# Attention: features written to DRAM part by part and read back by SyncE; the first scores ahead of the first decays

**Trace summary.** The page is one execution under the profiler, slowest core; times in us unless marked ns, Lnnn a source line. Parts: engine busy times, 40 slices in busy tenths (PEclk is TensorE's granted clock), DMA queues, the critical chain, the costliest instruction groups (busy, mean ns, idle before and its releaser), DMA issues. The chain is left out here.

```text
span 1325.6 us, 25926 instructions
## 1 busy us (share of the span) xinstructions
PE 898.7 (68%) x9215; PEld 615.0 (46%) x9215; DVE 762.6 (58%) x1639; ACT 540.1 (41%) x1192; POOL 483.9 (37%) x529
## 2 busy tenths in 40 slices
PE   3669787786968665039973959975766783407993
PEld 2345363443536342027761348724655663106772
DVE  7466474756647476102227149999999999401223
ACT  4456564655646452024432630015555540104441
POOL 2343324333332330634441000007777770172442
PEclk9978686867868697569995979997798887758997
DMA  4240312404041204136643670000001100016665
GB/s 133 71 135 11 125 66 71 133 5 135 6 130 67 70 4 192 40 108 185 182 123 98 203 184 1 0 0 0 1 0 64 32 8 24 12 52 174 182 180 165
DMA packets 134916, 111.76 MB, mean 84 GB/s; under 512 B 27248, under 2 KB 120368, under 8 KB 134384
## 3 DMA queue, kind: packets, MB, share of 16 engines
q1 hardware_dynamic: 112368, 82.88, 21.8%
q10 hardware_dynamic: 17328, 16.98, 4.0%
q0 software_dynamic: 5120, 10.53, 2.4%
HBM read 64.80 MB, written 45.43 MB: 83 GB/s over the span
## 5 line engine op out<-in xcount | busy, mean ns | idle before, releaser
L623 DVE TENSOR_SCALAR a_mag<-a_pS 128x1024 int32<-128x1024 int32 (+1 forms) x192 | 178.3, 952 | 173.7 <-PE a_pS L830 171.9
L397 ACT ACTIVATE a_pw<-a_mag,a_eps_a 128x1024 f32<-128x1024 f32 (+1 forms) x192 | 175.1, 933 | 103.0 <-DVE a_mag L623 100.5
L285 POOL TENSOR_TENSOR a_pw<-a_pw,a_decay 128x256 f32<-128x256 f32 x128 | 96.4, 757 | 248.6 <-ACT a_pw L397 248.4
L1120 POOL DMA_INDIRECT ys_dram<-f_yo,f_who x96 | 92.2, 960 | 141.5 <-DVE f_yo L1320 124.8
L1308 DVE TENSOR_SCALAR f_ysT<-f_bY,f_b2s 128x256 f32<-128x256 f32 x48 | 23.2, 484 | 174.6 <-PE f_bY L1408 144.6
L830 PE MATMUL a_pS<-a_qf,a_kf 64*64 64x192 bf16 (+3 forms) x1536 | 116.8, 280 | 9.0 <-DVE a_mag L623 8.0
L1667 POOL TENSOR_TENSOR d_pb_p<-d_Q,d_s_sb 128x512 f32<-128x512 f32 x32 | 37.4, 1169 | 195.3 <-ACT d_s_sb L1767 195.3
L1163 ACT ACTIVATE f_hs<-f_bH,f_b1s 128x256 f32<-128x256 f32 x192 | 75.4, 475 | 67.0 <-PE f_bH L1398 41.9
L2140 PE MATMUL d_c<-d_pb_p,d_ident 128*128 128x256 f32 x256 | 72.9, 455 | 43.3 <-POOL d_pb_p L1673 43.3
L1388 PE MATMUL f_bA<-ident,f_xs 128*128 128x128 f32 x96 | 21.5, 307 | 115.7 <-DMA f_xs<-xs_dram 64.6
L862 PE MATMUL a_pOff<-a_pw,a_vo 128*18 128x64 f32 x3584 | 96.7, 243 | 0.0
(11 more groups left out here) (342 smaller groups left out, 1796.7 us busy)
## 6 DMA issues: line engine op xcount, KB each, us to landing
parts_scratch<-a_parts SPq DMA_DIRECT2D x32, 384.0 KB, 3.4
f_w1s<-in_L_ffn_w_dram SPq DMA_DIRECT2D x48, 256.0 KB
f_w2s<-in_L_ffn_w_dram SPq DMA_DIRECT2D x48, 256.0 KB
a_kf<-parts_scratch ACTq DMA_DIRECT2D x16, 512.0 KB, 5.5
a_qf<-parts_scratch ACTq DMA_DIRECT2D x16, 512.0 KB, 6.5
xs_dram<-blank SPq DMA_DIRECT2D x12, 516.0 KB, 5.2
f_xs<-xs_dram SPq DMA_DIRECT2D x48, 129.0 KB
parts_scratch<-a_parts SPq DMA_DIRECT2D x16, 256.0 KB, 3.7
```

The source lines that it names most:

```text
L285: pool.tensor_tensor(own, own, decay[:, k, m, hf:NP:2, :], ALU.mult)\
L397: act.activation(pw[:, n % 4, 0:N], mag[:, n % 3, 0:N], ACT.Square, bias=eps_a[:, 0:1])\
L623: dve.tensor_scalar(mag[:, n % 3, 0:2 * N].bitcast(I32).rearrange("p (l t) -> p l t", l=2), pS[:, 2 * (n % 2):2 * (n % 2) + 2, 0:N].bitcas ...
L1120: pool.indirect_dma_start(ys_dram[f][:, :], bass.IndirectOffsetOnAxis(ap=who[:, q, a:a + 1], axis=0), yo[:, q, a, :], None).then_inc(ys_ou ...
```

**Starting point.**

| | before |
|---|---|
| time, median of 3 runs | 1315.13 us (1314.65 to 1319.74) |
| the profiled execution's own time | 1327.44 us |
| its span in the profile | 1325.6 us |
| busy: TensorE, VectorE, ScalarE, GpSimd | 898.7, 762.6, 540.1, 483.9 us |
| idle of TensorE ahead of line 811, eight batches | 60.8 us |
| feature writes, from issue to landing | 3.4 us (384 KB), 3.7 us (256 KB) |
| feature reads, from issue to landing | 5.5 us (keys), 6.5 us (queries) |

**Reference program.**

```python
def attn_a(x, W):                       # x is layer-normalised before
    qkvgr = jnp.einsum('btc,oc->bto', x, W)
    q, k, v = qkvgr[..., :C], qkvgr[..., C:2*C], qkvgr[..., 2*C:3*C]
    log_g = jax.nn.log_sigmoid(qkvgr[..., 3*C:])
    log_G = jnp.cumsum(log_g, axis=1).transpose(0, 2, 1)
    Q, K, V = heads(q), heads(k), heads(v)
    S = jnp.einsum('bhtd,bhsd->bhts', Q, K)
    Tm = DEG * jnp.log(jnp.abs(S) + EPS) + jnp.log(scale)      # DEG = 2
    Z = Tm + log_G[..., :, None] - log_G[..., None, :]
    Z = jnp.where(mask, Z, -jnp.inf)                           # causal
    P = jnp.exp(Z - Z_rowmax)
    O = jnp.einsum('bhts,bhsd->bhtd', P, V)
    return O / jnp.sum(P, axis=-1)[..., None]

x = x + attn_a(layernorm(x), W_a)
x = x + experts(layernorm(x), ...)
x = x + delta_rule(layernorm(x), ...)
x = x + experts(layernorm(x), ...)
```

**Patch.** SyncE waits for one part after the other and issues its two writes (queries, keys) as soon as that part exists. When all six writes have landed, SyncE itself issues the four reads of the features; the function `fetch` of ScalarE, its two calls and its waits go. In the first batch, TensorE computes the scores of units 0 and 1 ahead of the decay matmuls.

```diff
             def features(bb, k):
-                sp.wait_ge(s["split_hi"], 2 * bb + 2)
-                sp.wait_ge(s["split_mid"], 2 * bb + 2)
-                sp.wait_ge(s["split_lo"], 2 * bb + 2)
-                for t, at in enumerate((Q_AT, K_AT)):
-                    for c in range(3):
+                for c, done in enumerate(("split_hi", "split_mid", "split_lo")):
+                    sp.wait_ge(s[done], 2 * bb + 2)
+                    for t, at in enumerate((Q_AT, K_AT)):
                         sp.dma_start(scratch[k, t, :, at[c], :],
                                      parts[:, t, c, :].unsqueeze(1).broadcast_to([P, len(range(NPARTS)[at[c]]), T]))\
                             .then_inc(s["parts_out"], 16)
+                sp.wait_ge(s["parts_out"], 96 * bb + 96)
+                for hf, done in enumerate(("feat_even", "feat_odd")):
+                    for t, f in ((1, kf), (0, qf)):
+                        sp.dma_start(f[:, k, hf::2, :],
+                                     scratch[k, t].rearrange("(p r) c t -> (r c) p t", p=NP)[:, hf::2, :])\
+                            .then_inc(s[done], 16)
...
-            def fetch(bb, k):
-
-                act.wait_ge(s["parts_out"], 96 * bb + 96)
-                if bb >= 2:
-                    act.wait_ge(s["s_ps"], NU * (bb - 1))
-                for hf, done in enumerate(("feat_even", "feat_odd")):
-                    for t, f in ((1, kf), (0, qf)):
-                        act.dma_start(f[:, k, hf::2, :],
-                                      scratch[k, t].rearrange("(p r) c t -> (r c) p t", p=NP)[:, hf::2, :])\
-                            .then_inc(s[done], 16)
...
                     if n == SUMS + 2:
-                        fetch(b + 1, 1 - k)
                         token_decay(b + 1, 1 - k)
...
             reaches(0)
-            fetch(0, 0)
             for m in range(NM):
                 decays(0, 0, m, first=True)
...
             sums(0)
+            scores(0, 0, 0)
+            scores(0, 0, 1)
             for m in range(NM):
                 decay_sums(0, m)
-            scores(0, 0, 0)
-            scores(0, 0, 1)
```

**After the run.** Faster: a run takes 2.4% less time than it did.

The changed kernel took 1285.1 us (median of 4 runs, 1282.66 to 1286.68) against 1316.8 us before (median of 4 runs, one more than the three known earlier): a ratio of 0.9756, 95% interval 0.9728 to 0.9784. The profiled execution spans 1283.8 us (1325.6 before). Of these 41.8 us, 32.0 lie in attention; the other 9.8 lie behind it, in layers that the change doesn't touch, and the timed runs, 31.7 us apart, don't show them. Busy times hardly moved (VectorE 764.1 us, TensorE 890.3), so it is waiting that went.

What follows compares the result with a forecast made beforehand. Attention was taken as bound by hand-overs, most clearly the running sums' trip through DRAM. 24.5 us off in seven batches plus 5.7 us at the start, 30 us together, gave 1285 us, range 1270 to 1302.

Steps and rivals of the forecast that it cites:

- The bound: Attention: hand-overs bind, clearest the running sums through DRAM; TensorE idle 49.2 us in 7 waits, 7.0 us each.
- Its size: Batches 1 to 7: feature reads start 3.5 us earlier, taking 3.5 of 7.0 us off each wait, 24.5 us.
- ScalarE freed of issuing counts nothing: Each batch: ScalarE is freed of 3.6 us of issuing, counted as nothing, as TensorE would mostly wait longer for sums.
- The start: First batch: 4 us from the sums' read no longer sharing engines, 1.7 from first scores ahead; 5.7 us together.
- The other side: SyncE's queue: sums' writes queue behind moving reads; 1 us lost per batch against 3 won at start, 1319 us.

Runs made afterwards that it cites:

- another kernel with the new order: Changed kernel, but from the second batch on SyncE issues the feature reads only after the square where ScalarE issued them before; 1313.23 us, ratio 0.9979.

**Why the prediction was right, and the steps in it that were not.**

**The main cause.** Before each of the eight batches, running sums go through DRAM to the decay matmuls of TensorE. Their two writes landed 2.1 us after issue instead of 6.1, because the 2 MB of feature reads no longer ran beside them: while they landed in batch 1, the DMA engines moved 49 GB/s instead of 365. SyncE's wait for them fell from 39.8 to 11.6 us over batches 1 to 7, and attention ended 32.0 us earlier in the profile; the timed kernel went from 1316.8 to 1285.1 us. Cause and engine were told apart on the chip: with the reads issued early by ScalarE the kernel took 1283.36 us and the wait was 12.3 us; with the reads issued late by SyncE it took 1313.23 us and the wait was 38.1 us (there SyncE also wrote the sums 7.1 us late in seven batches, being busy with issuing the reads; that is not in this wait).

The Trainium skill, "DMA: Bandwidth & Descriptors", section "Issuing engines are not separate DMA queues", says that DMAs started from different engines run on the same 16 DMA engines and interleave. The trace agrees: writes of SyncE landed in 6.1 us beside reads issued by ScalarE and in 5.9 us beside late reads issued by SyncE itself.

**The bound (right).** The prediction read attention as bound by the trip of the sums through DRAM, 7.0 us of TensorE's idle time per batch, and not by a busy engine. TensorE's wait there fell from 49.2 to 24.3 us in 7 waits, and busy times hardly changed. (The 4.3 us that it read between the second write and the second read of the sums end at the first read, at 91.41 us; nothing hangs on it.)

**Its size (right by luck).** The prediction took off 3.5 us per batch, 24.5 in all; TensorE's wait lost 24.9. But the 3.5 us were the time by which the reads would start earlier, most of it for the earlier writes, and were counted as gained one for one. Both steps failed. They were read from batch 1, where TensorE waited 4.1 us for the sums; in the other six it waited 7.3 to 7.8. Before, the reads did not begin when their data had landed: in batch 2 the last write was issued by 134.81 us and the reads began at 140.11, 5.3 us later, when ScalarE came to them, while a write took 3.4 to 3.7 us to land. With the early writes alone the kernel took 1315.01 us, no gain at all. Nor was the shift 3.5 us: in batch 1 the reads began 2.2 us ahead of the sums' first write before (83.70 and 85.86), and 8.1 us ahead after (72.84 and 80.97), a shift of 6.0. What was gained is what the sums had lost to sharing, 4.0 us of SyncE's wait per batch; a still larger shift should give no more, but none was run. The two edits need each other: with SyncE issuing the reads, but all six writes waiting for all three parts, the kernel took 1300.33 us, as the reads still began only 2.3 to 4.5 us ahead of the sums.

**ScalarE freed of issuing counts nothing (right; the reason not shown).** With the reads issued early by ScalarE the kernel took 1283.36 us, as fast as with SyncE issuing them (1285.1 us). The issuing was also less than the 3.6 us per batch that were read from batch 1: in batch 2 it took 2.1 us. The reason given was that TensorE would only wait longer for the sums. With SyncE issuing the reads at ScalarE's old time TensorE did wait 57.5 us in 7 instead of 49.2, but there the sums were also written 7.1 us late in all, which is nearly the 8.3 us by which the wait grew.

**The start (right at the first square, less a little later).** 4 us from an earlier read of the sums and 1.7 from the order of the first scores were predicted. The first decay matmul came at 39.49 us instead of 43.48, as the first feature reads were over when the sums were read; the 4 us had been given without a row to work them out from. The first square, ScalarE's first work on a score, came at 48.68 instead of 54.43, 5.75 us. When the sums of batch 1 were written, 4.9 us were left. Where the other 0.85 us went is open. With the old order put back the first square was 1.8 us later, counted from the first decay matmul, and the square of unit 6 came at 58.67 us against 58.80, as if the order gained nothing. But TensorE's granted clock was 0.50 to 56 us in the profile with the new order, and 1.00 by then in the one with the old: eight score matmuls took 0.85 us against 0.52. In another kernel with the new order, whose clock was 1.00 from 54 us, that square came at 57.84.

**The other side (did not happen).** The reads were feared to stand ahead of the sums in one queue. Late reads do stand in the way: issued by SyncE at ScalarE's old time, they held the write of the sums back in SyncE's list by 0.6 to 2.0 us per batch. At 8 to 9 us ahead they are through, and nothing was left for the sums to wait behind.

**What to carry to other kernels.**

When a small transfer with a long chain behind it lands slowly, look at what bulk transfer runs in the same microseconds, whichever engine issued it, and move the bulk; here that was worth 4 us per batch with no computation changed. For the time at which a transfer starts, find which comes last, its data or the place of the issue in an engine's list: shifting the other moves nothing. An issue that is added to an engine's list also holds back what stands behind it there, here the sums by 0.6 to 2.0 us. Before following a gain of a microsecond or two from one profile to another, compare the granted clock of the two stretches.

**What the runs showed of the hardware.**

A queue of its own did not shield the small writes: 48 KB landed in 6.1 us while ScalarE's queue moved 2 MB, with the reads begun 2.2 to 2.5 us ahead, and in 5.9 us where reads and writes shared SyncE's queue, with the reads 2.1 to 3.4 us ahead. The Trainium skill, "DMA: Bandwidth & Descriptors", section "Queues, rings and completion order", says that a DMA engine takes packets of its queues in turn. By that alone the small writes should have come through sooner from a queue of their own, and these runs do not show it.

The same stretch of work, from the first decay matmul to the next sums, took 45.30 us at a mean granted clock of 0.84 and 48.09 us at 0.75 in consecutive batches of one execution (the kernel with the early writes alone; us, busy us of each engine, granted clock, DMA share, GB/s):

```profile
96.02:141.32 45.30, 40.43 (x838) 24.89 (x838) 31.06 (x55) 28.46 (x42) 12.90 (x17) 0.84 0.17 54
151.18:199.27 48.09, 43.76 (x838) 26.62 (x838) 31.27 (x55) 28.75 (x43) 12.91 (x17) 0.75 0.15 50
```

TensorE's busy time differs by as much (40.43 and 43.76 us). So a difference of 3 us in one batch of one profile can go with the clock, and gains of that size are better read from the waits.
